# A graph layer on one core: per-step lookup of source degrees, odd partition counts in two pieces, squares spread over two steps

### Which function is being tuned?

```python
deg = maximum(segment_sum(ones(25000), dst, N), 1); deg_isqrt = deg ** -0.5
h = maximum(layernorm(x), 0)                      # x is 100000 x 128, float32
msg = h[src] @ W1 + (h[src] * h[dst]) @ W2        # 25000 edges, sorted by dst
msg = msg * (deg_isqrt[src] * deg_isqrt[dst])
h_N = segment_sum(msg, dst, N) + h @ W1
g = where(h_N >= 0, h_N, 0.2 * h_N)
g = g / maximum(sqrt(sum(g * g, axis=1)), 1e-12)
return x + g
```

### Which lines change?

The table of norms, its one-hot counting and its gathers are gone. The sorted destinations are laid out as 128 rows of 196, and the differences of consecutive rows are kept in two float16 pieces (`ftab`). For each step VectorE compares the 512 source numbers, broadcast from DRAM, with the first entry of every row; TensorE multiplies the mask by the differences, which gives for each edge the row of destinations in which its source would stand; VectorE counts the matches in it, and adds those carried over from earlier rows. The degrees go through ScalarE's root beside the norms of the output. GpSimd gathers five steps ahead throughout. The statistics take two rows in one instruction, by an interleaved view. Transfers of 97 and of 106 partitions are split at a multiple of 16. Of ScalarE's 16 squares a step, three, two and five run within the step and six in the next one. The index columns are turned before the chain for the destination degrees.

```diff
+        srow = sb("srow", [P, BUFS, TE * P])
+        ge = sb("ge", [P, 2, 2, TE * P], F16)
+        first = sb("first", [P, 1])
+        ftab = sb("ftab", [P, 2, RW], F16)
+        fcar = sb("fcar", [P, 1], F16)
+        fcarf = sb("fcarf", [P, 1])
+        s4 = sb("s4", [P, Q, 2])
+        cnt = sb("cnt", [P, TE])
+        deg = sb("deg", [P, TE])
...
-        bst = sb("bst", [P, TS, 6])
-        msum = sb("msum", [P, TS])
...
-        var = sb("var", [P, 2, TS])
+        bst = sb("bst", [P, 2, TS * 3])
+        mean = bst[:, :, 1::3]
+        m2 = bst[:, :, 2::3]
...
+        def whole(n):
+            return [(0, n // 16 * 16), (n // 16 * 16, n)] if n % 16 else [(0, n)]
         def chunk(t, s, i, d):
             if i is not None and i + d == STEPS - 1:
-                return t[(STEPS - 1) * CH:N, :].rearrange("(p t) f -> p (t f)", t=TD), LASTP
-            return t[bass.ds(s(d) * CH, CH), :].rearrange("(p t) f -> p (t f)", t=TD), P
+                return t[(STEPS - 1) * CH:N, :].rearrange("(p t) f -> p (t f)", t=TD), whole(LASTP)
+            return t[bass.ds(s(d) * CH, CH), :].rearrange("(p t) f -> p (t f)", t=TD), whole(P)
+        def more(i, d):
...
+            for a, at in ((0, 0), (1, 1)):
+                for lo, hi in ((0, 112), (112, P - 1)):
+                    sp.dma_start(fdp[at + lo:at + hi, a, :], flat(dst, lo * RW, hi * RW, hi - lo)).then_inc(s_fd, 16)
+            sp.dma_start(fdp[P - 1:P, 0, 0:RL], flat(dst, (P - 1) * RW, E, 1)).then_inc(s_fd, 16)
+            sp.wait_ge(s_endc, 1)
             sp.dma_start(nfd, nf16[:]).then_inc(s_nfd, 16)
+            sp.dma_start(srcd, natf[:, 0, :]).then_inc(s_nfd, 16)
+            sp.wait_ge(s_nfd, 32)
+            same_flat = nfd.rearrange("q w -> (q w)")
+            src_flat = srcd.rearrange("q w -> (q w)")
+            def load_srow(s, d):
+                sp.dma_start(
+                    srow[:, s.buf(d), :],
+                    src_flat[bass.ds(s(d) * (TE * P), TE * P)].rearrange("(o w) -> o w", o=1).to_broadcast([P, TE * P]),
+                ).then_inc(srow_loaded[s.buf(d)], 16)
+            for i in range(3):
+                load_srow(Step(0, 0), i)
...
-                    src_rows, np_ = chunk(x, s, i, 0)
+                    src_rows, parts = chunk(x, s, i, 0)
                     for half, loaded in enumerate((x_loaded, x_loaded2)):
                         f = slice(half * TD * D // 2, (half + 1) * TD * D // 2)
-                        sp.dma_start(xin[0:np_, s.buf(), f], src_rows[:, f]).then_inc(loaded[s.buf()], 16)
+                        for lo, hi in parts:
...
+                if has(i, 3):
+                    if has(i, -1):
+                        sp.wait_ge(ge_done, s())
+                    load_srow(s, 3)
...
-            def gather_norms(s, d):
-                b = s.buf(d, XBUFS)
-                for k in range(TE):
-                    gather(nsrc[:, b, k:k + 1], ntab, stage[:, b, 2 * TE + k:2 * TE + k + 1], tab_limit, nsrc_got[b])
             stage_gather(Step(0, 0), 0)
             stage_scatter(Step(0, 0), 0)
-            for i in range(EARLY):
+            for i in range(AHEAD):
                 gather_rows(Step(0, i), i, 0)
-            pool.wait_ge(s_ntab, 32)
-            for i in range(NORMS):
-                gather_norms(Step(0, i), 0)
             def do(s, i):
-                if has(i, NORMS):
-                    gather_norms(s, NORMS)
-                ahead = AHEAD if i is None or i >= UN else EARLY - sum(j <= i for j in SKIPS)
-                if has(i, ahead) and i not in SKIPS:
-                    gather_rows(s, i, ahead)
+                if has(i, AHEAD):
+                    gather_rows(s, i, AHEAD)
...
+            dve.wait_ge(s_turn, 1)
+            for a in range(3):
+                for h in range(2):
+                    last = dve.tensor_copy(idx[:, :, a, :, h],
+                                           turned[a][:, h * P:h * P + Q].rearrange("p (b q) -> p b q", q=2))
+            last.then_inc(s_idx, 1)
...
+                dve.tensor_copy(idl[:, :, h], turned[3][:, h * P:h * P + Q])
+                dve.tensor_scalar(s4[:, :, h], turned[0][:, h * P:h * P + Q], 0.25, None, ALU.mult)
+            dve.wait_ge(s_turn, 2)
...
-            def onehot(g, k, wait):
-                if wait:
...
-            dve.reciprocal(tabs, tabq).then_inc(s_tabr, 1)
...
+            dve.wait_ge(s_fd, 16 * 5)
+            chain(dve.tensor_scalar(fdp[:], fdp[:], BEYOND, None, ALU.min))
+            chain(dve.tensor_copy(first[:], fdp[:, 0, 0:1]))
+            chain(dve.memset(first[0:1, :], -1.0))
+            dve.tensor_scalar(cjk[:, 0, :], fdp[:, 1, :], first[:, 0:1], None, ALU.is_equal, ALU.add, accum_out=fcarf[:])
+            chain(dve.tensor_tensor(fdd, fdp[:, 0, :], fdp[:, 1, :], ALU.subtract))
+            dve.tensor_copy(fcar[:], fcarf[:])
+            dve.tensor_scalar(fdp[:, 0, :], fdd, 7, None, ALU.logical_shift_right)
+            chain(dve.tensor_scalar(fdp[:, 1, :], fdd, 127, None, ALU.bitwise_and))
+            dve.tensor_scalar(ftab[:, 0, :], fdp[:, 0, :], 32.0, None, ALU.mult)
+            dve.tensor_scalar(ftab[:, 1, :], fdp[:, 1, :], 0.25, None, ALU.mult).then_inc(s_ftab, 1)
...
+            def row_masks(s, d, i=None):
+                h = s.buf(d, 2)
+                dve.wait_ge(srow_loaded[s.buf(d)], s.dma(d))
+                if i is None or i + d >= 2:
+                    dve.wait_ge(lk_done, s(d - 1) * 2)
+                dve.tensor_scalar(ge[:, h, 0, :], srow[:, s.buf(d), :], first[:, 0:1], None, ALU.is_ge)
+                dve.tensor_scalar(ge[:, h, 1, :], srow[:, s.buf(d), :], first[:, 0:1], None, ALU.is_equal
+                                  ).then_inc(ge_done, 1)
+            def count_pair(s, d, half):
+                dve.wait_ge(lk_done, s(d) * 2 + (half + 1))
+                for k in range(2):
+                    last = dve.tensor_scalar(cjk[:, half * 2 + k, :], pe_x[:, k * RW:(k + 1) * RW],
+                                             s4f[:, bass.ds(s(d) * TE + (half * 2 + k), 1)], None,
+                                             ALU.is_equal, ALU.add, accum_out=cnt[:, half * 2 + k:half * 2 + k + 1])
+                last.then_inc(cnt_done, 1)
+            def degrees(s, d):
+                dve.wait_ge(cnt_done, s(d) * 2 + 2)
+                dve.scalar_tensor_tensor(deg[:], cnt[:], 1.0, pe_x[:, 2 * RW:2 * RW + TE], ALU.max, ALU.add
+                                         ).then_inc(dg_chain, 1)
+                dve.wait_ge(dg_chain, s(d + 1))
+                dve.tensor_tensor(d2[:, TD + TE:TD + 2 * TE], deg[:], ndf[:, bass.ds(s(d) * TE, TE)], ALU.mult
+                                  ).then_inc(dg_done, 1)
+            for d in range(2):
+                row_masks(Step(0, 0), d, 0)
+            for half in range(2):
+                count_pair(Step(0, 0), 0, half)
+            degrees(Step(0, 0), 0)
+            row_masks(Step(0, 0), 2, 0)
+            for half in range(2):
+                count_pair(Step(0, 0), 1, half)
+            dve.wait_ge(dd_ready, 1)
+            dve.reciprocal(rd[:], dd[:]).then_inc(rd_ready, 1)
+            degrees(Step(0, 0), 1)
...
+            def row_pair(s, d, at, rows):
+                return dve.bn_stats(bst[:, s.buf(d, 2), at * 3:(at + 2) * 3], rows)
+            def stats_dense(s, d, i=None):
+                b = s.buf(d)
+                dve.wait_ge(x_loaded[b], s.dma(d) + more(i, d))
+                for t in range(0, TD, 2):
                     if t == TD // 2:
-                        dve.wait_ge(x_loaded2[b], s.dma(d))
-                    dve.bn_stats(bst[:, t, :], xin[:, b, t * D:(t + 1) * D])
+                        dve.wait_ge(x_loaded2[b], s.dma(d) + more(i, d))
+                    row_pair(s, d, t, xin[:, b, t * D:(t + 2) * D].rearrange("p (r f) -> p f r", r=2))
+            def stats_edges(s, d):
+                e = s.buf(d, XBUFS)
                 dve.wait_ge(xs_got[e], s.dma(d, TE, XBUFS))
-                for t in range(TE):
-                    dve.bn_stats(bst[:, TD + t, :], xs[:, e, t, :])
+                for t in range(0, TE, 2):
+                    row_pair(s, d, TD + t, xs[:, e, t:t + 2, :].rearrange("p r f -> p f r"))
                 dve.wait_ge(xd_got[e], s.dma(d, TE, XBUFS))
-                for t in range(TE):
-                    last = dve.bn_stats(bst[:, TD + TE + t, :], xd[:, e, t, :])
+                for t in range(0, TE, 2):
+                    last = row_pair(s, d, TD + TE + t, xd[:, e, t:t + 2, :].rearrange("p r f -> p f r"))
                 last.then_inc(bn_done, 1)
-            def stats_sums(s, d):
+            def stats_guard(s, d):
                 dve.wait_ge(bn_done, s(d + 1))
-                dve.tensor_tensor(msum[:], bst[:, :, 1], bst[:, :, 4], ALU.add)
-                dve.tensor_tensor(mdif[:], bst[:, :, 1], bst[:, :, 4], ALU.subtract)
...
-                                  ALU.add, ALU.mult)
```

(183 more changed lines are left out.)

192 lines of the change are left out of this document (40 added, 152 removed).

### What does the profiler show before the change?

The page is one execution under the profiler, slowest core; times in us unless marked ns, Lnnn a source line. Parts: engine busy times, 40 slices in busy tenths (PEclk is TensorE's granted clock), DMA queues, the critical chain, the costliest instruction groups (busy, mean ns, idle before and its releaser), DMA issues.

```text
span 1254.5 us, 22446 instructions
## 1 busy us (share of the span) xinstructions
PE 812.1 (65%) x5912; PEld 742.5 (59%) x5912; DVE 891.7 (71%) x3467; ACT 773.0 (62%) x3041; POOL 945.9 (75%) x890
## 2 busy tenths in 40 slices
PE   0699498887666656756657657657657577578520
PEld 0333487776666656746657657647657577577520
DVE  4799568898677667767667657767767677579570
ACT  0377278788585575665665665666666657669550
POOL 0477788888888877877877877877877777778671
PEclk9999688899897887887877887877878878789765
DMA  0511105445253443533533534534435435344330
GB/s 17 177 48 48 43 26 180 140 147 181 102 185 112 156 143 107 184 126 119 178 121 125 178 118 126 175 116 135 172 112 160 152 113 193 115 142 152 135 119 32
DMA packets 67875, 160.26 MB, mean 128 GB/s; under 512 B 19819, under 2 KB 39854, under 8 KB 61502
## 3 DMA queue, kind: packets, MB, share of 16 engines
q1 hardware_dynamic: 42664, 122.67, 28.9%
q0 software_dynamic: 25088, 36.20, 9.5%
HBM read 83.94 MB, written 77.34 MB: 129 GB/s over the span
## 4 chain that ended last, share of the span: by engine, by line
POOL 67%; issue 20%; DVE 5%; DMA 3%; PE 2%; ACT 1%; POOLq 1%; SPq 0%; DVEq 0%; ACTq 0%
POOL xd L454 19%; POOL nsrc L454 17%; POOL xs L454 16%; POOL out L459 13%; DMA xin<-in_x 2%; POOL stage L465 1%; DVE xo L817 1%; POOL sstage L470 1%; DMA xo<-in_src 1%; PE pt L1063 1%; ACT junk L951 1%; DVE bst L774 1%; PE pt L1060 0%; DVE ybuf L872 0%; DVE oe L809 0%
## 5 line engine op out<-in xcount | busy, mean ns | idle before, releaser
L1060 PE MATMUL pt<-ident,xin 128*128 128x128 f32 x784 | 257.4, 328 | 294.0 <-DVE mean L791 294.0
L1063 PE MATMUL pt<-nident,mean 128*128 128x128 f32 x1568 | 346.6, 324 | 0.0
L1060 PEld LDWEIGHTS pt<-ident,xin 128*128 128x128 f32 x784 | 135.7, 173 | 304.7 <-issue 192.3
L1063 PEld LDWEIGHTS pt<-nident,mean 128*128 128x128 f32 x1568 | 306.8, 243 | 0.0
L454 POOL DMA_INDIRECT xd<-in_x,stage x196 | 251.6, 1284 | 59.7 <-issue 59.7
L454 POOL DMA_INDIRECT nsrc<-norm_table,stage x196 | 237.4, 1211 | 59.8 <-issue 59.8
L459 POOL DMA_INDIRECT out<-oe,sstage x196 | 222.4, 1135 | 68.9 <-issue 67.6
L454 POOL DMA_INDIRECT xs<-in_x,stage x196 | 207.5, 1059 | 53.3 <-issue 53.3
L1073 PE MATMUL pu<-w,ct 128*128 128x128 f32 x1568 | 217.8, 287 | 42.7 <-ACT ct L935 42.6
L951 ACT ACTIVATE junk<-ybuf 128x128 bf16<-128x128 f32 x784 | 231.0, 306 | 2.0 <-DVE ybuf L872 2.0
L1073 PEld LDWEIGHTS pu<-w,ct 128*128 128x128 f32 x1568 | 200.6, 201 | 49.4 <-ACT ct L935 48.7
(11 more groups left out here) (146 smaller groups left out, 1317.0 us busy)
## 6 DMA issues: line engine op xcount, KB each, us to landing
xin<-in_x SPq DMA_DIRECT2D x96, 512.0 KB, 5.2
out<-xo SPq DMA_DIRECT2D x48, 1024.0 KB
edge_rows<-oe SPq DMA_DIRECT2D x49, 256.0 KB
same<-same_segment SPq DMA_DIRECT2D x49, 128.0 KB, 6.4
xs<-in_x,stage POOLq DMA_INDIRECT x196, 6.2
xd<-in_x,stage POOLq DMA_INDIRECT x196, 3.2
nsrc<-norm_table,stage POOLq DMA_INDIRECT x196, 2.4
out<-oe,sstage POOLq DMA_INDIRECT x196, 2.2
```

What stands on the lines that cost most here:

```text
L1060: pe.matmul(pt[:, q % 2, f], xin[:, s.buf(), col * D:(col + 1) * D], ident[:], is_transpose=True, start=True, stop=False)
L1063: last = pe.matmul(pt[:, q % 2, f], mean[:, s.buf(0, 2), col:col + 1].to_broadcast([P, D]), nident[:], start=False, stop=True)
```

### How long did it take before?

| what | before |
|---|---|
| median of 3 runs | 1270.48 us (1265.15 to 1273.81) |
| the profiled execution's own span | 1254.5 us |
| TensorE, VectorE, ScalarE, GpSimd busy | 65%, 71%, 62%, 75% |
| DMA queues moved | 160.26 MB, mean 128 GB/s |
| first indirect gather begins | 45.9 us |

### What was predicted before the run?

GpSimd's queue of indirect transfers was taken to bound the kernel, VectorE close behind. 206 us from the steps less 15, plus 12 for index columns and 23 for last load and store: 1270 - 226 = 1044 us, range 1000 to 1105.

### What happened to the run time?

The kernel now needs 21.6% less time.

The changed kernel takes 994.46 us (median of 4 runs, 991.34 to 1002.78) against 1269.26 us before; the ratio is 0.784, with a 95% interval of 0.780 to 0.788. The forecast was 1044 us, and its range began at 1000 us. The profiled execution spans 992.8 us.

The account below looks back on a forecast made before the run.

Parts of the forecast that it names:

- 12 x 1.47 us plus two copies, 18.1 us a step: GpSimd's queue in each step without the norm gathers: 12 transfers at 1.47 us and two small copies, 18.1 us.
- VectorE needs 17.8 us, and together about 19 us a step: In each step, VectorE needs 17.8 us, GpSimd near 18 us; waiting for each other, about 19 us.
- Less about 15 us because the dense work already catches up in the kernel before: Over the steps: about 15 us deducted from the 206 us of 48 steps x (23.3 - 19.0).
- The index columns are ready some 12 us earlier: In the head, before the first gather: index columns ready earlier, a gain of some 12 us.
- The last load and the last store, 23 us together: At the end: load of 20.35 us and store wait of 14.99 us become 5 to 6 each, saving 23 us.
- The counting costs nothing by itself: In the head: one-hot counting holds the dense work back until about 150 us, but costs no time by itself.
- The chain mask, lookup, count, degree, root, scale over three engines stretches the loop beyond 23.5 us: Rival, within a step: VectorE's loop exceeds 23.5 us, total about 1290 us; chance of slower by over 1%: 0.03.

### Why was the prediction right in its cause and wrong in its size?

The main cause of the gain is that GpSimd's queue of indirect transfers, which sets the pace of the kernel before, has 12 instead of 16 in a step. Taking the four norm gathers of a step alone out of the kernel before, and leaving the table of norms and its counting, took 1086.5 us against 1261.8: 175 us. Putting four small gathers a step back into the changed kernel took 1190.6 us against 994.5. The forecast said so, and had the direction. The measured 994.5 us lies 49.5 us below its 1044 and 5.5 us below its range.

**"12 x 1.47 us plus two copies, 18.1 us a step."** This step failed: it took a mean price from the old queue for the price of a transfer in the new one. (Its arithmetic is also loose: 16 x 1.47 us is 23.5, not 23.3.) The traces show two parts. One belongs to the transfer: 1.0 us and 0.3 us of issue time. The other is time in which an instruction of VectorE holds a transfer, so that it ends about 0.87 us behind that instruction; the two long holders are the leaky pass (2.3 us a step, over 2048 elements, the same tensor read twice) and the run of 16 short instructions that makes the result `xo`. Counted from the 18th to the 44th leaky pass, a step of the kernel before took 23.0 us: 15.9 in transfers at 1.0 us, 4.6 between instructions, 1.9 held and 0.6 in copies and small lengthenings. In the kernel after, from the 14th to the 46th, it took 19.6 us and not 18.1: 12.0, 3.4, 3.1 and 1.1. The first two parts fell by 5.2 us, just what the forecast takes off a step; the held part did not shrink with the transfers but grew by 1.2 us, and the rest by 0.5. The run of 16 instructions held 20 transfers in the kernel before and 35 in the kernel after; the leaky pass held 46 and 42. With four small gathers a step put back into the changed kernel the held part was 1.8 us again.

What the held time costs in all is seen in the changed kernel with another form of the leaky pass, of the same 2.3 us, that reads the tensor once and sums it. The time above 1.0 us of all transfers over 1.5 us fell from 137 to 45 us, and the kernel took 925.6 us. The Trainium skill, "SBUF — State Buffer", "Who interferes with whom", says that a VectorE instruction with two SBUF inputs contends with a GpSimd instruction that reads SBUF, and that whichever is issued later waits until the first is done. By that rule a transfer waits for the end of such an instruction; the trace agrees for 77 of 79 long transfers, which end 0.85 to 0.90 us after a run of them. It agrees less for the other order: a pass that began just behind a transfer took at most 0.06 us longer. In the run of 16 instructions several transfers pass at 1.0 us.

**"VectorE needs 17.8 us, and together about 19 us a step."** The first was close: where VectorE is full, until about 280 us, the step is 17.2 us. The second is the term that was mis-sized most. It hid two regimes, as GpSimd's lead of five steps lasts for the first 13: 17.2 us, then 19.6 us. The mean is 18.6 us. Against 19.0 this is 48 x 0.4 = 20 us of the miss. The two errors ran against each other: the queue-bound steps were longer than forecast, the first ones shorter. Dropping the lookup of source degrees from the steps took off 109 us of VectorE's work and 10 us of time, so its cost on VectorE is nearly all hidden.

**"Less about 15 us because the dense work already catches up in the kernel before."** No row gave this size. Counted between the first leaky pass and the last, the 48 steps of the kernel before took 1042.2 us, 76 us less than 48 x 23.3, since its queue had worked ahead from 45.9 us to the first pass at 159.6. So the steps, with the last load among them, gave 150.2 us where the forecast had about 206, and the head gave 99.9 us where it had 12. These errors, 56 us too much and 88 us too little, leave 32. That the sum came within 50 us owes something to luck.

**"The index columns are ready some 12 us earlier."** Mis-sized: the first gather began 25.5 us earlier. The forecast counted the removed conversions and the moved transposes, and not that splitting the transfers of odd partition counts speeds up the first loads too. With these transfers in one piece, the first gather began at 31.9 instead of 20.4 us. This is 13 us of the miss, counted at the first gather.

**"The last load and the last store, 23 us together."** Right in size. With the transfers of 97, 106 and 127 partitions in one piece the kernel took 1027.5 us, 33 us more; between the profiled runs, 36.9 us apart, 12.6 us lie between the last steps and 13.1 us behind the last leaky pass, 25.7 us together, and 10.8 us at the start.

**"The counting costs nothing by itself."** It held while the queue had 16 transfers a step, as far as the trace shows (it hardly pauses from the first gather on), and no longer with 12: then GpSimd runs out of its allowed lead, and in the kernel before without its norm gathers it pauses for 10.7 and 7.3 us and is busy 36.25 of 50 us at 200 to 250 us. From that kernel's 1086.5 us to 994.5 us there are 92 us. The split was worth 33 us in the kernel after; if it is worth as much here, the other 59 us come with the removed counting, the earlier index columns and the cheaper statistics. Of those no run shows each alone.

**"The chain mask, lookup, count, degree, root, scale over three engines stretches the loop beyond 23.5 us."** It didn't happen: the lookup runs two steps ahead of its use, and in the first regime VectorE is busy 49.78 of 50 us, so it waits for nothing there. Moving ScalarE's squares, to which the forecast gave no time, is worth nothing that can be measured: with all 16 squares of a step in one step the kernel took 989.9 us.

The rest of the 49.5 us is about 3 us at the two ends, and 14 us that come from comparing a profile with a median: the forecast subtracted from 1270 us a sum read in a run that spanned 1254.5.

### What carries over to other kernels?

- Price a queue by its shortest instruction and by what holds the long ones, not by the mean. Time for which another engine holds the queue need not go with the instructions that are removed; here it grew from 1.9 to 3.1 us a step. Before scaling a mean, look at the minimum and at what ends where the long ones end.
- When a bound is relieved, add up the time regime by regime (who leads, how long the lead lasts), and ask of each part of the change, here the split transfers, whether it acts in the head too.
- An instruction off the critical path can be the one that lengthens it: here the form of VectorE's leaky pass, at the same length, was worth 69 us.

### What did the runs show of the hardware that was not expected?

- An indirect transfer of 128 rows keeps GpSimd for 1.0 us, whether a row is 512 bytes or 4 bytes, and the next follows 0.3 us later.
- One that is held by VectorE ends 0.85 to 0.90 us after VectorE's run of two-input instructions. A run of 16 short ones (4.3 us) counts as one: in the steady part the longest transfer took 4.42 us. The single pass of 2.3 us held all 42 transfers of the kernel after that began well inside it, and none that began within 0.02 us of its start. Why some pass through the run of 16 stays open.
- Not only the long instructions hold: the 33 transfers that began in a product of two SBUF tensors (0.69 us), 0.25 us or more before its end, took 1.17 to 1.49 us, and the 33 in a comparison that reads one float32 tensor and writes float16 (0.47 us) took 1.17 to 1.19 us. Not held were the 45 in a scan that reads one of its tensors from PSUM (1.27 us), and the 54 in the leaky pass that reads one tensor and sums (2.28 us).
- Statistics of two rows of 128 in one VectorE instruction, by an interleaved view, take 2.74 us for 16 rows against 3.18 us one row at a time in a steady step.
- TensorE's granted clock was 1.00 at 100 to 200 us, where VectorE was full and TensorE busy 82% of the time, and 0.89 at 400 to 500 us, where GpSimd's queue set the pace and TensorE was busy 78%. With the leaky pass that reads one tensor it is 0.97 over the whole run, against 0.90.
